# Late turns of a convolution, attention and expert kernel: scatters in one piece, earlier late routing, and half of the late expert weights issued by ScalarE

## The chip, the cores and the metric

One core of one Trainium2 chip. The metric is the device time of one execution, in microseconds (us). The five engines are named as in the profile: PE (TensorE's matmuls; PEld its weight loads), DVE (VectorE), ACT (ScalarE), POOL (GpSimd) and SP (SyncE); a q behind a name (SPq, ACTq) is that engine's queue, when it issues DMAs.

## The reference

A tokenizer, one attention layer and one expert layer, in fp32, for 128 batches:

```python
h = layernorm(x)                                    # x: 128 batches of 128 x 64 x 3
h = relu(conv(layernorm(relu(conv(h, 5x3))), 5x2))
h = relu(conv(layernorm(h), 5x2))                   # 256 output channels
tokens = layernorm(h as 128 x 128) @ out_w + out_b  # 128 tokens of 64 numbers
x = concat(tokens, txt)                             # 205 tokens a batch
x = x + mlstm(rmsnorm-like(x))                      # gated attention, 64 wide
for each token: the 2 best of 16 experts, softmax of the two logits
    y += gate * (gelu(x @ w1[e] + b1[e]) @ w2[e] + b2[e])   # 64 -> 128 -> 64
out = layernorm(x + y) * gamma + beta
```

## The kernel before

The 128 batches are 16 groups of 8. A group is also a **segment** of 1,640 tokens for the expert layer: 13 columns of up to 128 tokens, with two experts each, so 26 rows of indices. The kernel is written by hand for five engines; each runs its own list of instructions and waits on semaphores. The outer loop has 22 **turns** (`t`), each with 12 **places** (`k`) at which an engine does a piece of expert work between its other work. In turn t run, side by side: conv 1 and conv 2 of group t, conv 3 of group t-1, the tokens and the first half of the attention of group t-2, the rest of the attention of t-3, and the expert layer of the groups before. A convolution is 128x512 matmuls in three passes (f16 halves: high x high, high x low, low x high), issued from L1499. Its input is made in two halves: ACT makes the high half (`high`, L1102, instruction at L1106), then POOL the low half, the rest that the high half left (`low`, L1381, instruction at L1385). After LayerNorm on DVE (L764, L765) PE can't begin a convolution before `low` is done.

The expert layer of a segment goes like this:

- **Save.** `save` (L562) writes the group's rows and logits to DRAM (`tok_dram`), `load_segment` (L570) fetches the logits back in another layout, `load_rows` (L619) the token rows.
- **Route.** DVE: `choose` (L881) picks the two experts, PE sums the counts (`count`, L1581), DVE: `take_offsets` (L909) and `assign` (L915) turn them into slots. `routed_at(t, last)` says which segment is routed in turn t, early (`last` False, at place 2 and 3) or at the end of the turn. Before, only segment 15 is routed at the end of a turn (18).
- **Scatter.** POOL writes the tokens to their experts' slots with 26 indirect DMAs (`scatter`, L1427, L1438), one instruction for each index column. A segment has 11 slots of 4 tiles of 128 rows; a tile has one expert.
- **Steps.** 176 slots. For each: SP loads the tile (`load_tile`, L632), SP loads the weights of its four tiles' experts, 4 DMAs with the expert's number read into a register (`load_experts`, L549), PE multiplies (L1599), transposes the next tile (L1604) and multiplies the result of the one before (L1610); ACT evicts (`evict`, L1242, L1246, L1251), DVE adds the bias (L952), SP stores the result (`store_result`, L639). Until the last turns a step has room between two other pieces of PE work; from turn 17 on the steps are most of what PE has.
- **Gather and close.** POOL gathers each token's two results with 26 indirect DMAs (`gather`, L1441, L1455). `close_first` (L954) weighs and adds them to the attention's output that SP fetched into `stream` (`load_stream`, L646), ACT takes the root (`close_root`, L1088), `close_last` (L971) finishes the LayerNorm, SP stores it (`store_chunk`, L654).

`plan` (L46) sets ahead of time in which turn, place and POOL gap each of these stands. POOL has four gaps a turn, A to D, between its four pieces of low-half work: conv 3's first input (`act3`), conv 2's (`act2`), the next group's conv 1 (`act1`, called low 0 below; conv 2's low 1), and conv 3's second piece (`res`). `room` is how many of the indirect DMAs go in each gap: 26 gathers in gap A (after `act3`), 20 scatters in gap B (between low 1 and low 0) and the last 6 in gap C (after low 0). `move_rows` (L1458) issues them.

The late expert weights (slots 157 to 175) are already shared: SP issues the DMAs of tiles 0 and 1, ACT those of 2 and 3.

## Time and profile before

| | |
|---|---|
| runs of the kernel | 2139.93, 2141.57, 2148.96 us; median 2141.57 |
| the profiled execution | 2144.14 us, its span 2142.3 us |
| granted clock over the span | 0.88 of full |
| PE busy | 1786.1 us (83%) |
| DVE / ACT / POOL busy | 1390.6 / 1226.3 / 1143.1 us |
| POOL's low halves of 3 convolutions | 183.0 us |
| POOL's scatters, gathers | 473.9 us (416), 408.8 us (390) |

Turns are told from PE's first conv 1 matmul: turn 4 begins at 328.6, turn 5 at 421.2, turn 6 at 540.1, turn 14 at 1430.2, turn 15 at 1541.9 us; turn 16 (no conv 1 or 2 any more) from about 1650, turn 17 from about 1753, turn 18 from about 1863, the last expert step ends at 2066.6. "Granted clock" is the share of TensorE's full clock that it had: 1.00 is 2.4 GHz, 0.50 is 1.2 GHz. In a timeline row the idle time before an instruction and what ended it stand in brackets; "issue" means that nothing in the trace shows what.

### The profile page before, as it was taken

The numbers are of one execution on the slowest core, as the hardware profiler recorded it, in microseconds if no ns is written. First come the engines' busy times: TensorE is split into PE (matmuls) and PEld (weight loads), VectorE is DVE, ScalarE is ACT, GpSimd is POOL, SyncE is SP. The second block draws the span as 40 slices with busy tenths as digits, with TensorE's granted clock in tenths as the row PEclk, the third lists the DMA queues.
The fourth block names the chain that finished last, engine by engine and source line by source line (L and its number), as shares of the span: only waits on it lengthen the run. The fifth ranks groups of instructions, "written<-read, shape, count | busy, mean of one in ns | idle before, by whom it ended". The sixth has DMA issues, their size and how long they took to land.

```text
span 2142.3 us, 33122 instructions
## 1 busy us (share of the span) xinstructions
PE 1786.1 (83%) x9872; PEld 1048.9 (49%) x9872; DVE 1390.6 (65%) x3080; ACT 1226.3 (57%) x2741; POOL 1143.1 (53%) x1036
## 2 busy tenths in 40 slices
PE   3689889899989999999999999999999876864540
PEld 1234444455555555555555555555555554554440
DVE  3343667746678787778787868686877574644232
ACT  2335574648585767676767667676666555442220
POOL 3110111705565757575757575766666677176534
PEclk9899999979999999999999999999998877665555
DMA  4000010224354535354444454545454555567531
GB/s 163 15 18 18 1 46 1 71 74 133 101 146 106 152 105 154 103 143 120 133 124 133 119 139 111 143 113 142 119 134 115 139 140 141 149 162 194 143 89 27
DMA packets 330963, 234.59 MB, mean 110 GB/s; under 512 B 122848, under 2 KB 315232, under 8 KB 330656
## 3 DMA queue, kind: packets, MB, share of 16 engines
q1 hardware_dynamic: 295352, 199.49, 33.4%
q0 software_dynamic: 26624, 26.93, 5.2%
q10 hardware_dynamic: 8808, 6.05, 1.0%
q8 instruction: 79, 1.29, 0.3%
q14 instruction: 100, 0.82, 0.1%
HBM read 169.67 MB, written 62.66 MB: 108 GB/s over the span
## 4 chain that ended last, share of the span: by engine, by line
POOL 43%; issue 37%; PE 9%; DVE 6%; ACT 2%; DMA 2%; SPq 1%; POOLq 0%; ACTq 0%
POOL xs_dram L1438 18%; POOL got L1455 15%; POOL act L1385 8%; PE conv_bank L1499 2%; PE double L1610 2%; POOL res L1385 2%; PE double L1599 2%; ACT x_room L1099 1%; PE double L1604 1%; DVE stats L747 1%; DMA x_tile<-xs_dram 1%; DVE full L764 0%; PE double L1560 0%; SPq L559 0%; DVE full L765 0%
## 5 line engine op out<-in xcount | busy, mean ns | idle before, releaser
L1499 PE MATMUL conv_bank<-act,w_hi 128*128 128x512 f16 x2400 | 739.0, 390 | 61.7 <-POOL act L1385 45.0
L1438 POOL DMA_INDIRECT xs_dram<-rows,slot x416 | 473.9, 1139 | 134.3 <-issue 125.9
L1455 POOL DMA_INDIRECT got<-es_dram,slot x390 | 408.8, 1048 | 187.0 <-issue 115.5
L1385 POOL TENSOR_TENSOR act<-full,act 128x512 f16<-128x512 f32 x128 | 183.0, 1455 | 602.5 <-ACT act L1106 602.5
L1499 PE MATMUL conv_bank<-act,w_lo 128*128 128x512 f16 x1200 | 466.1, 388 | 0.0
L1499 PEld LDWEIGHTS conv_bank<-act,w_hi 128*128 128x128 f16 x2400 | 235.2, 100 | 359.1 <-issue 93.3
L1499 PEld LDWEIGHTS conv_bank<-act,w_lo 128*128 128x128 f16 x1200 | 119.0, 99 | 152.6 <-issue 12.8
L1599 PE MATMUL double<-xT,expert 64*128 64x128 f32 x1216 | 119.9, 320 | 83.5 <-issue 37.0
L1242 ACT ACTIVATE xT<-double 128x256 f32<-128x256 f32 x176 | 66.4, 377 | 206.8 <-PE double L1610 181.9
L1610 PE MATMUL double<-expert,hid 128*128 128x64 f32 x1216 | 171.6, 289 | 5.7 <-ACT hid L1246 5.7
L1246 ACT ACTIVATE hid<-double,expert 128x128 f32<-128x128 f32 x608 | 172.5, 372 | 4.0 <-issue 4.0
L1610 PEld LDWEIGHTS double<-expert,hid 128*128 128x128 f32 x1216 | 165.5, 211 | 8.2 <-issue 6.5
L1599 PEld LDWEIGHTS double<-xT,expert 64*128 64x128 f32 x1216 | 89.0, 205 | 148.3 <-issue 101.3
L1119 ACT ACTIVATE x_room<-conv_bank,cb 128x512 f32<-128x512 f32 x48 | 33.0, 687 | 210.0 <-PE conv_bank L1499 205.2
L952 DVE TENSOR_TENSOR o_tile<-o_tile,expert 128x256 f32<-128x256 f32 x152 | 72.4, 478 | 121.3 <-ACT o_tile L1251 121.2
L1099 ACT ACTIVATE x_room<-x_room,shift,rstd 128x192 f32<-128x192 f32 x256 | 128.7, 599 | 6.6 <-DVE shift L759 6.6
L747 DVE BATCH_NORM_STATS2 stats<-x_room 128x6 f32<-128x192 f32 x256 | 77.1, 375 | 63.7 <-ACT x_room L1119 54.3
L1604 PE MATMUL double<-ident,x_tile 128*128 128x128 f32 x352 | 87.4, 335 | 31.9 <-DMA x_tile<-xs_dram 31.9
L764 DVE TENSOR_TENSOR full<-x_room,gam 128x1536 f32<-128x1536 f32 x32 | 64.2, 2007 | 66.0 <-ACT x_room L1099 66.0
L1085 ACT ACTIVATE lnv<-var,eps 128x8 f32<-128x8 f32 x64 | 19.3, 301 | 152.8 <-DVE var L753 152.8
L1099 ACT ACTIVATE h<-h,shift,rstd 128x128 f32<-128x128 f32 x256 | 101.8, 492 | 0.2 <-DVE shift L759 0.2
L765 DVE TENSOR_TENSOR full<-full,bet 128x1536 f32<-128x1536 f32 (+1 forms) x64 | 96.2, 1503 | 2.2
(264 smaller groups left out, 3411.6 us busy)
## 6 DMA issues: line engine op xcount, KB each, us to landing
expert<-in_experts SPq DMA_DIRECT2D x598, 128.5 KB
x_tile<-xs_dram SPq DMA_DIRECT2D x176, 128.0 KB
es_dram<-o_tile SPq DMA_DIRECT2D x176, 128.0 KB
x_room<-in_x SPq DMA_DIRECT2D x16, 768.0 KB, 4.5
stream<-tok_dram SPq DMA_DIRECT2D x16, 768.0 KB
tok_dram<-tm SPq DMA_DIRECT2D x15, 576.0 KB
xs_dram<-rows,slot POOLq DMA_INDIRECT x416
got<-es_dram,slot POOLq DMA_INDIRECT x390
```

What stands on the lines that cost most here:

```text
L747: last = dve.bn_stats(stats[k][:, b, :], source(k, b))
L765: dve.tensor_tensor(full_of(k), full_of(k), gains(k, bet), ALU.add).then_inc(norm_ready[k], 1)
L952: dve.tensor_tensor(o[:, :, :], o[:, :, :], experts[WHICH[q]][:, :, 192:256], ALU.add).then_inc(expert_result_ready, 1)
L1099: last = act.activation(source(k, b), source(k, b), ACT.Identity, bias=shift[:, k, b:b + 1], scale=rstd[k][:, b:b + 1])
L1246: last = act.activation(hid[hidden % 2][:, n, :], tile[:, n % 2, 128 * (n // 2):128 * (n // 2) + 128], ACT.Relu, bias=experts[WHICH[hidden ...
L1385: last = pool.tensor_tensor(halves(k, 1)[:, w], full_of(k)[:, w], halves(k, 0)[:, w], ALU.subtract)
L1438: pool.indirect_dma_start(xs_dram[s.no % XR], bass.IndirectOffsetOnAxis(ap=slot[0:p, s.no % GR, m, col:col + 1], axis=0), rows[0:p, rows_a ...
L1455: pool.indirect_dma_start(got[BUFFER[c]][0:p, col - first, m, :], None, es_dram[s.no % ER][0:s.slots * QR], bass.IndirectOffsetOnAxis(ap=s ...
L1499: mm = pe.matmul(dst, wt[k][:, o:o + T], src[:, half, w_in, :, kh:kh + J], start=(n == 0), stop=(n == last_n))
L1599: mm = pe.matmul(tile[:, n % 2, at_:at_ + 128], wt[q, n, 0:128], xT[q, at_:at_ + 128], start=True, stop=True)
L1604: mm = pe.transpose(tile[:, 1, 256 + 128 * n:384 + 128 * n], x_tiles[turned_ % XRING][:, 2 * n:2 * n + 2, :].rearrange("p n f -> p (n f)") ...
L1610: mm = pe.matmul(tile[:, 0, 256 + 64 * n:320 + 64 * n], hid[result % 2][:, n, :], experts[WHICH[result]][:, n, 128:192], start=True, stop= ...
```

## The change

It has these parts:

1. `room` is (26, 26, 0, 0): all 26 scatters of a segment go in gap B, between low 1 and low 0; gap C is empty.
2. `routed_at`: segments 13 and 14 are routed at the end of turns 16 and 17, as 15 at the end of 18, and not early in turns 17 and 18. Their scatters go in the last gap of those turns. The plan then puts the steps of slots 143 and on earlier: slot 143 in turn 17 at place 9 instead of turn 18 at place 0. There are 191 steps instead of 195, and turn 20 has 4 instead of 12.
3. Weights of slots 143 to 175 are loaded from place 0 of the turn after routing, half of them by ACT: 66 weight DMAs on ACT instead of 38.
4. A result is stored at the place after its step if the next step's place is later. The last one leaves in turn 20, not in turn 21 behind `store_chunk` and `load_stream`.
5. `save` and `load_segment` are issued by ACT in turns 16, 17 and 18 (before: in 18), after `turned_copy`.
6. `forget` is split: ACT reads its PSUM tile (`forget_read`) ahead of `high(1)`, and takes exp and log after.
7. `turned_copy` moves ahead of `close_root`; `gate_exp` ahead of `log_den`; on DVE `take_offsets` moves behind `weigh`, and `assign` behind `norm_gains(3)`.
8. `load_stream` follows the store of the chunk before at place 4 (before: behind `load_x`), and waits for `chunk_done`. The output is made in `y_square` and stored from there, so `close_first` waits for the store of the chunk before ahead of its square.

```diff
-                room = (26, 20, 6, 0)[gap] if t < NG else 26
+                room = (26, 26, 0, 0)[gap] if t < NG else 26
...
-                    while room > 1 and seg_scatter < len(segs) and (segs[seg_scatter].routed - (segs[seg_scatter].routed == NG + 3),
-                                                                    3 if segs[seg_scatter].routed == NG + 3 else 1) <= (t, gap):
+                    while room > 1 and seg_scatter < len(segs) and ((segs[seg_scatter].routed - 1, 3) if segs[seg_scatter].routed > NG
+                                                                    else (segs[seg_scatter].routed, 1)) <= (t, gap):
...
-            weight = after(None, routed * PLACES + (6 if routed < NG + 3 else 0) + q - seg_of_slot[q].slot0)
+            weight = after(None, routed * PLACES + (0 if routed > NG else 6) + q - seg_of_slot[q].slot0)
...
-            if weight[0] >= (NG + 2) * PLACES + 9:
+            if weight[0] >= (NG + 1) * PLACES:
                 act_weights.setdefault(weight[0], []).append(q)
...
-            moved.setdefault(step_place.get(k + 1, out_place[q] + 1), []).append((k + 1, 1, q))
+            at = min(step_place.get(k + 1, out_place[q] + 1), out_place[q] + 1)
+            moved.setdefault(at, []).append((k + 1 if at == step_place.get(k + 1) else -1, 1, q))
...
-            return [s for s in SEGS if (s.routed == t + 1 == NG + 3 if last else s.routed == t < NG + 3)]
+            return [s for s in SEGS if (s.routed == t + 1 > NG if last else s.routed == t <= NG)]
...
             def load_stream(c):
-                if c:
-                    sp.wait_ge(chunk_stored, streamed(c - 1))
+                wait(sp, chunk_done, c)
...
+                if (t, 1) in CLOSE:
+                    load_stream(CLOSE[t, 1])
                 expert_rows(t, 5)
                 if on(t + 1):
                     load_x(t + 1)
-                if (t, 1) in CLOSE:
-                    load_stream(CLOSE[t, 1])
...
-                dve.tensor_tensor(y, y, stream[:, 0:n, D_:2 * D_], ALU.add).then_inc(chunk_done, 1)
+                dve.tensor_tensor(y_square[:, 0:n], y, stream[:, 0:n, D_:2 * D_], ALU.add).then_inc(chunk_done, 1)
...
+                if on(t - 2):
+                    forget_read(t - 2)
                 if on(t):
                     high(1, t, conv_done[2], t * 2)
                 if on(t - 2):
-                    forget(t - 2)
+                    forget_log(t - 2)
...
-                if t == NG + 2:
-                    save(act, NG - 1)
+                if on(t - 3) and t >= NG:
+                    save(act, t - 3)
                     for s in routed_at(t, True):
                         load_segment(act, s)
```

POOL before, in the turn that gathers segment 3, one of the bulk (`act3<-full0` is conv 3's first input, `act2` low 1, `act1` low 0; `res` conv 3's second piece; xN is a count of equal instructions):

```order
L1385 TENSOR_TENSOR act3<-full0,act3 128x8x64 x2
L1455 DMA got<-es_dram3,slot 128x64 x24
L1455 DMA got<-es_dram3,slot 104x64 x2
L1385 TENSOR_TENSOR act2<-full1,act2 128x8x64 x3
L1438 DMA xs_dram2<-rows,slot 5632x64 x20
L1385 TENSOR_TENSOR act1<-full0,act1 128x8x64 x3
L1438 DMA xs_dram2<-rows,slot 5632x64 x6
L1385 TENSOR_TENSOR res<-full1,res 128x8x64 x2
```

And the same turn in the changed kernel:

```order
L1393 TENSOR_TENSOR act3<-full0,act3 128x8x64 x2
L1463 DMA got<-es_dram3,slot 128x64 x24
L1463 DMA got<-es_dram3,slot 104x64 x2
L1393 TENSOR_TENSOR act2<-full1,act2 128x8x64 x3
L1446 DMA xs_dram2<-rows,slot 5632x64 x26
L1393 TENSOR_TENSOR act1<-full0,act1 128x8x64 x3
L1393 TENSOR_TENSOR res<-full1,res 128x8x64 x2
```

Six scatters have moved from behind low 0 to ahead of it; this holds in every turn with a scatter up to 14.

POOL at the end of the program, before, from conv 3's last `res` on (es_dram5 holds the results of segment 11, es_dram3 of 15; xs_dram1, 2 and 0 are scattered from segments 13, 14 and 15):

```order
L1385 TENSOR_TENSOR res<-full1,res 128x8x64 x2
L1455 DMA got<-es_dram5,slot 128x64 x24
L1455 DMA got<-es_dram5,slot 104x64 x2
L1438 DMA xs_dram1<-rows,slot 5632x64 x26
L1455 DMA got<-es_dram0,slot 128x64 x24
L1455 DMA got<-es_dram0,slot 104x64 x2
L1438 DMA xs_dram2<-rows,slot 5632x64 x26
L1438 DMA xs_dram0<-rows,slot 5632x64 x26
L1455 DMA got<-es_dram1,slot 128x64 x24
```

And in the changed kernel:

```order
L1393 TENSOR_TENSOR res<-full1,res 128x8x64 x2
L1446 DMA xs_dram1<-rows,slot 5632x64 x26
L1463 DMA got<-es_dram5,slot 128x64 x24
L1463 DMA got<-es_dram5,slot 104x64 x2
L1446 DMA xs_dram2<-rows,slot 5632x64 x26
L1463 DMA got<-es_dram0,slot 128x64 x24
L1463 DMA got<-es_dram0,slot 104x64 x2
L1446 DMA xs_dram0<-rows,slot 5632x64 x26
L1463 DMA got<-es_dram1,slot 128x64 x24
```

The scatters of segments 13 and 14 each stand one gather of 26 earlier; the scatter of 15 now has two gathers and not a scatter just ahead of it.

ACT at the end of turn 16, in the changed kernel (`tm` are the token rows to save, `xT`, `hid` and `o_tile` the expert steps' evictions); before, the two rows of `tm` are followed at once by `xT`, since SP issued the four DMAs:

```order
L1228 ACTIVATE tm0<-double1 128x8x16
L1228 ACTIVATE tm1<-double1 77x8x16
L568 DMA tok_dram<-tm0 128x8x144
L569 DMA tok_dram<-tm1 77x8x144
L576 DMA wide0<-tok_dram 128x12x16
L576 DMA wide0<-tok_dram 104x16
L1248 ACTIVATE xT<-double2 128x256
```

The four DMAs stand between the copies and the evictions of the steps after place 8, and the two of `wide0` wait for the landing of the two of `tok_dram`.

## Rows read from the trace of the kernel before

**Rows 1.** The page, the chain that ended last: share of the span by engine.

```profile
POOL 43%; issue 37%; PE 9%; DVE 6%; ACT 2%; DMA 2%; SPq 1%; POOLq 0%; ACTq 0%
```

**Rows 2.** Windows: stretch, length, busy us (instructions) of PE, PEld, DVE, ACT, POOL; granted clock; DMA share; GB/s.

```profile
1430.00:1541.00 111.00, 103.66 (x613) 59.83 (x611) 87.37 (x191) 74.98 (x170) 73.12 (x63) 0.97 0.47 128
...
1850.00:1950.00 100.00, 59.59 (x312) 42.94 (x312) 61.21 (x157) 32.19 (x92) 57.86 (x56) 0.62 0.59 156
1950.00:2050.00 100.00, 62.41 (x328) 55.05 (x329) 24.40 (x34) 31.40 (x112) 65.68 (x66) 0.50 0.62 171
```

**Rows 3.** Waits: engine, line, releaser; us in total, times, longest.

```profile
POOL act L1385 <- ACT act L1106: 602.5, 47, 39.8
...
DVE stream L962 <- DMA stream<-tok_dram: 44.3, 9, 5.9
```

**Rows 4.** Timeline of POOL in turn 14: start, duration, what, idle before.

```profile
1491.43 4.14 POOL L1385 TENSOR_TENSOR act<-full,act 128x512 f16<-128x512 f32 x3 [2.89 <-ACT act L1106]
1495.74 1.02 POOL L1438 DMA_INDIRECT xs_dram<-rows,slot  x1 [0.17 <-issue]
...
1523.77 1.51 POOL L1438 DMA_INDIRECT xs_dram<-rows,slot  x1 [0.30 <-issue]
1528.91 5.93 POOL L1385 TENSOR_TENSOR act<-full,act 128x512 f16<-128x512 f32 x3 [3.63 <-ACT act L1106]
```

**Rows 5.** Timeline of PE: conv 1 of turns 6 and 14, its end in 14, conv 1 of 15.

```profile
540.06 0.59 PE L1499 MATMUL conv_bank<-act,w_hi 128*128 128x512 f16 x2
...
1430.17 0.59 PE L1499 MATMUL conv_bank<-act,w_hi 128*128 128x512 f16 x2
...
1471.87 1.54 PE L1523 MATMUL double<-arena,average 128*128 128x410 f32 x4
...
1541.91 0.59 PE L1499 MATMUL conv_bank<-act,w_hi 128*128 128x512 f16 x2
```

**Rows 6.** Timeline of ACT in turn 14, around the high halves of conv 2.

```profile
1489.65 1.70 ACT L1106 ACTIVATE act<-full 128x512 f16<-128x512 f32 x3
1491.21 0.97 ACT L1170 ACTIVATE arena<-double,acol 128x820 f32<-128x820 f32 x1
...
1493.05 0.89 ACT L1172 ACTIVATE arena<-arena 128x820 f32<-128x820 f32 x1
```

**Rows 7.** Timeline of POOL in turn 18: scatters of segments 14 and 15.

```profile
1902.76 1.01 POOL L1438 DMA_INDIRECT xs_dram<-rows,slot  x1 [0.30 <-issue]
...
1934.42 1.18 POOL L1438 DMA_INDIRECT xs_dram<-rows,slot  x1 [0.30 <-issue]
1943.91 1.31 POOL L1438 DMA_INDIRECT xs_dram<-rows,slot  x1 [8.31 <-DMA rows<-tok_dram]
```

**Rows 8.** Timeline of POOL at the end of turn 4: the low halves of conv 1.

```profile
416.69 4.49 POOL L1385 TENSOR_TENSOR act<-full,act 128x512 f16<-128x512 f32 x3
```

**Rows 9.** Timeline of PE in turn 4, and conv 1 of turn 5.

```profile
408.84 1.06 PE L1534 MATMUL double<-arena 64*128 64x205 f32 x4 [6.07 <-DVE st L832]
...
421.24 0.61 PE L1499 MATMUL conv_bank<-act,w_hi 128*128 128x512 f16 x2 [0.67 <-POOL act L1385]
```

**Rows 10.** Windows after two pauses of PE in turns 3 and 4.

```profile
409.00:413.00 4.00, 4.00 (x15) 1.89 (x16) 3.93 (x7) 4.00 (x11) 3.39 (x3) 0.50 0.06 18
430.00:454.00 24.00, 21.82 (x106) 12.21 (x107) 8.64 (x22) 11.13 (x26) 1.81 (x2) 0.51 0.36 99
```

**Rows 11.** Timeline of PE in turn 17: a wait for expert weights.

```profile
1800.42 1.23 PE L1599 MATMUL double<-xT,expert 64*128 64x128 f32 x8 [6.16 <-DMA expert<-in_experts]
```

**Rows 12.** Timeline of ACT in turn 18: after save and load_segment.

```profile
1921.36 0.38 ACT L1242 ACTIVATE xT<-double 128x256 f32<-128x256 f32 x1 [7.94 <-issue]
```

**Rows 13.** Timeline of POOL to the end of the program.

```profile
1980.18 1.18 POOL L1455 DMA_INDIRECT got<-es_dram,slot  x1 [0.30 <-DMA es_dram<-o_tile]
...
2027.65 0.96 POOL L1455 DMA_INDIRECT st<-es_dram,slot  x1 [14.74 <-DMA es_dram<-o_tile]
...
2090.98 0.95 POOL L1455 DMA_INDIRECT got<-es_dram,slot  x1 [29.74 <-DMA es_dram<-o_tile]
```

More of the change, by code:

```diff
@@ L620, in load_rows @@
                 z = rows_before(s)
+                sp.wait_ge(tokens_saved, 32 * (s.last + 1))
                 if z:
@@ L657, in store_chunk @@
                 for p, l_, h_ in pieces(s, lo, hi):
-                    sp.dma_start(token_rows(out_rows, s, p, l_, h_), stream[0:p, l_ - lo:h_ - lo, 0:D_]).then_inc(chunk_stored, 16)
+                    sp.dma_start(token_rows(out_rows, s, p, l_, h_), y_square[0:p, l_ - lo:h_ - lo, :]).then_inc(chunk_stored, 16)
             ROWS_AT = {}
@@ L694, in _ @@
                 expert_rows(t, 8)
-                if on(t - 3) and t < NG + 2:
+                if on(t - 3) and t < NG:
                     save(sp, t - 3)
@@ L699, in _ @@
                 for s in SEGS:
-                    if s.routed - 1 == t and t < NG + 2:
+                    if s.routed - 1 == t and t < NG:
                         load_segment(sp, s)
@@ L1058, in _ @@
                 bias_results(t, 10)
-                for s in routed_at(t, True):
-                    take_offsets(s)
-                    assign(s)
                 if on(t - 2):
@@ L1065, in _ @@
                     weigh(t - 2)
+                for s in routed_at(t, True):
+                    take_offsets(s)
                 if on(t - 1):
                     norm_gains(3, t - 1, norm_lo_ready[1], t + 1 if on(t) else NG)
+                for s in routed_at(t, True):
+                    assign(s)
                 bias_results(t, 11)
@@ L1166, in square_h, with forget_read @@
                 act.activation(A["sq_b"], A["h"], ACT.Square).then_inc(out_squares_ready, 1)
-            def forget(g):
+            def forget_read(g):
                 act.wait_ge(filled["f"], g + 1)
@@ L1357, in _ @@
                     relu(2, t, 1)
+                for s in routed_at(t, True):
+                    gate_exp(s)
                 if on(t - 2):
                     log_den(t - 2)
-                for s in routed_at(t, True):
-                    gate_exp(s)
                 evict(t, 11)
```

7 lines of the change are left out of this document (5 added, 2 removed).

## The prediction

> **What bounds the kernel now.** I read the windows first, then the waits, then the timelines of POOL and PE at the same place in several turns, and last the end of the program. Two stages with different limits come out.
>
> In the bulk, turns 6 to 14, PE is busy 103.7 us of 111 at a granted clock of 0.97 [rows 2]: PE bounds. Its turns take (1541.91 - 540.06) / 9 = 111.3 us from one conv 1 to the next [rows 5]. POOL mostly waits for ACT's high halves [rows 3], so the chain that ended last gives it 43% [rows 1] without POOL being short of time in the mean. What counts is one place: low 0, the low half of the next group's conv 1. In turn 14 it ends at 1528.91 + 5.93 = 1534.8, and PE starts on it at 1541.9 [rows 4, 5]. So low 0 has 7.1 us in hand.
>
> In the late turns PE has too little to do and each engine waits for another: PE is busy 60 of 100 us, at 0.62 and 0.50 of the clock [rows 2]. From the scatter of segment 15, begun at 1943.9 [rows 7], to the end of the span, 2142.3, pass 198.4 us. POOL pauses in them for 14.7 us ahead of segment 14's gather and 29.7 us ahead of 15's, for stores of results [rows 13].
>
> **Part 1: six scatters ahead of low 0.** I follow the loop from conv 1 to the next conv 1 through POOL, in turn 14: the row behind conv 1's last matmul starts at 1471.87, so conv 1 with what stands between its parts takes 41.7 us; from there to low 1, over relu, LayerNorm on DVE and ACT's high half, it is 1491.43 - 1471.87 = 19.6 us [rows 4, 5]. The split of `forget` (part 6) puts its two reads ahead of `high(1)`: ACT took 1493.05 - 1491.21 = 1.8 us for them [rows 6]; the high half comes so much later. Low 1 then takes 5.7 us, between 4.1 (turn 14) and 5.9 (low 0 there). The 26 scatters: 20 took 1525.28 - 1495.74 = 29.5 us in turn 14, 1.48 each, which makes 38.4 for 26 [rows 4]; segment 14's 26, with less beside them, took 1935.6 - 1902.8 = 32.8 [rows 7]. I take 37.5, since the load in the bulk stays, with 0.6 for the steps between. Low 0 is then started at once (POOL's pause of 3.6 us ahead of it goes, as its high half is made by then), for 4.8 us, between 4.5 (turn 4 [rows 8]) and 5.9 (turn 14). Sum: 41.7 + 19.6 + 1.8 + 5.7 + 37.5 + 0.6 + 4.8 = 111.7 us; ends 109 to 113.
>
> PE by itself would be quicker than today: part 6 frees PE's wait for that PSUM tile, part 7 frees one for ACT's `tm`, 1.6 us each by my estimate from PE's idle of 111 - 103.7 = 7.3 in turn 14 [rows 2], and part 8 takes up to 5.9 us (44.3 in nine times) from DVE, which waits for `stream` every turn [rows 3]. That would make some 106. So PE would now wait for low 0 at each conv 1, about 5 us. Such a wait has a second price. After a pause of 6.1 us at 408.8 [rows 9] PE had 0.50 of the clock for the next 4 us and, [rows 10], did in them the work of 2; so 2 us a turn, between 0 and 3.4. Turn: 111.7 + 2 = 113.7, against 111.3. Over nine turns that is +21; turn 4, whose conv 1 of turn 5 already waited 0.67 us for low 0 [rows 9], takes the whole 6 scatters, +9; turn 5 lost much to 24 us at half clock [rows 10] behind a late x tile, which now comes earlier, -8. Bulk: **+22**, between -10 and +35.
>
> The Trainium skill, SBUF — State Buffer, "Who interferes with whom", says that VectorE and GpSimd take a shared pair of ports as an exclusive lock, so that a POOL operation can be stretched by what DVE does beside it. Low 0 at 4.5 and 5.9 us for equal work agrees, and by that rule a POOL that runs while DVE waits for PE would be quicker by itself; this is the second rival below.
>
> **Parts 2, 3, 5, 7: the late turns up to segment 15's scatter.** The places of the new order, and what they add or take ahead of that scatter:
>
> - Turn 16: ACT issues `save`, waits for its landing and issues `load_segment`. In turn 18 that held ACT for 7.9 us [rows 12]; some lies beside PE's work: +6.4. `assign` of 13 ahead of the steps there and the closing of its chunk: +7.2.
> - Turn 17: weights of slot 143 on are needed earlier, while SP issues its DMAs without pause. PE waited 6.2 us once already [rows 11], and now more slots come in the same turn; half of them go to ACT: +10.7 by my estimate (between 4 and 15; one and three quarters of that wait). ACT's `save`: +5. Steps of turn 18 that now stand here: +3. `assign` of 14: +6.9. Gone: the early `choose` and `assign` of 13 and their wait: -13.2. Together +12.4.
> - Turn 18: early routing of 14 gone, -9; four steps more ahead of the count, of which half is in PE's waits, +10. About +1.
>
> Scatter 15 starts about **27 us later** (15 to 40). ACT's weight DMAs, 28 more, stand in front of its evictions; I count 1.1 us for each pair net in the term of turn 17, not again.
>
> By the Trainium skill (Trainium Kernel Development and Optimization, Key Constraints) issuing DMAs from several engines saves only the sequencers' issue time, as they share the DMA engines. With the DMA share at 0.59 and 0.62 here [rows 2] those engines have room, so it would be the issue time that PE waits for, and the term could come out at nothing; if the transfers themselves were late, part 3 would gain nothing and the whole 15 stay.
>
> **Parts 2 and 4: behind it.** Before: 198.4 us. Now only 4 expert steps stand in turn 20 and the last result is stored right after its step, not in turn 21 behind two transfers that wait for a chunk. POOL then should run through: scatter 15 in 36 (1980.18 - 1943.91 = 36.3, with the step to the next [rows 7, 13]), gather 13 in 33, gather 14 in 33.6, and from the start of gather 15 to the end of the span 2142.3 - 2090.98 = 51.3, as before [rows 13]. The gather's 33 is below the 36 of the scatters, and POOL's rows between 1980.18 and 2027.65 - 14.74 = 2012.91 are just that gather: 32.7. Sum: 36 + 33 + 33.6 + 51.3 = 154; gain **44**. What covers PE here: the last steps must be done before gather 14 ends; I put the last result about 3 us ahead of that, so this cover is thin. Net of the 27: **-17**, between -35 and 0.
>
> **Part 8.** `load_stream` no longer waits behind `load_x`: DVE's waits of up to 5.9 us go [rows 3]. While low 0 holds PE, they are worth nothing. `close_first`'s new wait for a store, queued half a turn earlier, costs nothing; behind it on DVE would stand the gates of the next attention.
>
> **Sum.** +22 - 17 = +5: 2142.3 + 5 = 2147 for the span, 1.8 more for the execution as before, 2149; the profiled run lay 2.6 us over the median, so the forecast is **2147 us** (0.3% above 2141.6). A change of this kernel under 0.5%, 10.7 us, can't be told from none; so: no change.
>
> **The rivals.**
>
> 1. *Slower: the clock.* After each wait at conv 1 PE runs at half clock not for 4 us but for 8 or 10 (it was 24 at 430 to 454 [rows 10]); the cost is 4 to 5 a turn instead of 2. This is decided from the moment that low 0 ends later than PE reaches conv 1, so as soon as the loop exceeds PE's own 106 or so. Turn 116.2 to 116.7: 9 x 5.2 + 9 = +56, -8, -17: 2173. For: that stretch. Against: after the pause of 6.1 us, the size that I expect, it was 4. Chance 0.22.
> 2. *Faster: POOL speeds up while DVE waits.* Scatters at 36.0, low pieces at 4.5 each, so 41.7 + 19.6 + 1.8 + 4.5 + 36 + 0.6 + 4.5 = 108.7, and with waits of 2 to 3 us no loss of clock. 9 x -2.6 = -23, turns 4 and 5 at 0, late -17: 2102; with half of it 2122. For: low 0 at 4.5, segment 14's scatters at 32.8. Against: in the bulk DVE keeps its 87 us of 111 [rows 2]. Chance 0.18.
> 3. *Faster: the slack only is used up.* The gaps that go come back as others, PE's turn stays 111.3 with low 0 just in time: bulk 0 to +4, late -17: 2127. Chance 0.18.
> 4. *The late gain is eaten.* The last result is later than gather 14's end, or segment 15 starts 40 us later: bulk +22, late 0: 2164. Chance 0.14.
>
> The forecast itself has 0.28, its own range 2136 to 2158.
>
> **Range and chances.** 2112 to 2175 leaves out half of rival 2, and half of rival 1. Faster by more than 0.5% (under 2130.9): rival 2, two thirds of rival 3: 0.30. Slower (over 2152.3): rivals 1 and 4, less what of them falls below, with a part of the forecast's own range: 0.35. Within: 0.35.
>
> **What the profile of the changed kernel would show.** Right: in turns 6 to 14, PE's conv 1 has an idle of 3 to 6 us ahead of it, released by POOL's low half; 26 scatters in a row take 36 to 38.5 us; the turn is 112.5 to 115; a window of 4 us after the wait has a clock near half. ACT's gap ahead of `xT` in turns 16 and 17 is 6 to 8 us. Scatter 15 starts between 1985 and 2010, and gathers 13, 14 and 15 follow each other with no pause over 3 us. Wrong: turns at 109 or less with no wait for low 0, a pause ahead of gather 15, or scatter 15 that starts no later than now relative to turn 16.

## The result, and the profile after

The changed kernel takes 2120.07 us (median of 4 runs, 2114.96 to 2126.31), the kernel before beside it 2140.75. The ratio of the runs is 0.987, 95% interval 0.983 to 0.991: **faster by 1.3%**. The forecast was 2147 us, no change. The time lies in the range of 2112 to 2175 by luck: turns 4 to 14 missed their forecast by 42 us one way, the late turns by 23 us the other way. No change was forecast, and the gain is clear of its interval.

The two profiled executions, cut at conv 1 of turns 4, 6 and 15:

| stretch | before | after | difference | forecast |
|---|---|---|---|---|
| to conv 1 of turn 4 | 328.6 | 321.7 | -6.9 | 0 |
| turns 4 and 5 | 211.5 | 209.7 | -1.8 | +1 |
| turns 6 to 14 | 1001.9 | 983.5 | **-18.3** | **+21** |
| from turn 15 to the end of the span | 600.4 | 606.2 | **+5.8** | **-17** |
| span | 2142.3 | 2121.1 | -21.2 | +5 |

I told nothing apart in the first stretch. Its 6.9 us are a third of the difference of the spans, and they are not all the change's: in three variants of the changed kernel that do not differ from it there, this stretch took 321.8, 327.0 and 327.3 us.

On the page, the chain that ended last (answers to [rows 1]):

```profile
POOL 43%; issue 36%; PE 9%; DVE 6%; ACT 2%; DMA 2%; SPq 1%; ACTq 0%; POOLq 0%; DVEq 0%
```

It is as before, to a per cent, and hides all that changed. One turn of the bulk, turn 14 before [rows 2] and here turn 14 from its conv 1 on; columns as there:

```profile
1405.79:1514.90 109.11, 104.90 (x617) 60.67 (x618) 86.55 (x191) 75.47 (x172) 70.46 (x62) 0.97 0.48 130
```

109.1 us instead of 111.7, at the same clock, with nearly the same work on PE. POOL at the place of [rows 4], in the same turn:

```profile
1468.96 1.29 POOL L1393 TENSOR_TENSOR act<-full,act 128x512 f16<-128x512 f32 x1 [4.71 <-ACT act L1110]
1473.29 1.81 POOL L1446 DMA_INDIRECT xs_dram<-rows,slot  x1 [0.17 <-issue]
...
1510.65 0.99 POOL L1446 DMA_INDIRECT xs_dram<-rows,slot  x1 [0.30 <-issue]
1511.67 1.10 POOL L1393 TENSOR_TENSOR act<-full,act 128x512 f16<-128x512 f32 x1
```

Low 1, 26 scatters, low 0, with no pause between them: 1511.67 - 1473.29 = 38.4 us for the scatters with the steps between. PE at conv 1, the place of [rows 5]:

```profile
1405.79 0.60 PE L1507 MATMUL conv_bank<-act,w_hi 128*128 128x512 f16 x2 [0.45 <-POOL act L1393]
...
1514.90 0.60 PE L1507 MATMUL conv_bank<-act,w_hi 128*128 128x512 f16 x2 [0.40 <-POOL act L1393]
```

PE does wait for low 0 at each conv 1, as forecast, but not for 5 us: it is 8.7 and 4.5 us at conv 1 of turns 5 and 6, then 1.6 at turns 7 and 8, falling to 0.4 at turn 15. What stayed as it was is PE's idle of 2.5 us ahead of the last scores, for `st`, the masked scores that DVE makes:

```profile
1499.57 1.06 PE L1542 MATMUL double<-arena 64*128 64x205 f32 x4 [2.52 <-DVE st L833]
...
1499.57:1503.57 4.00, 4.00 (x20) 2.69 (x21) 3.93 (x7) 4.00 (x12) 3.09 (x4) 0.50 0.49 138
```

And DVE beside the last low half:

```profile
1508.25 1.22 DVE L766 TENSOR_TENSOR full<-full,bet 128x1024 f32<-128x1024 f32 x1
1515.19 0.42 DVE L953 TENSOR_TENSOR o_tile<-o_tile,expert 128x256 f32<-128x256 f32 x1 [5.72 <-ACT o_tile L1257]
```

From 1509.5 to 1515.2 DVE stands idle, and low 0 lies in that pause: it took 3.18 us, where before it took 5.93 with DVE at work beside it [rows 4]. But an idle DVE is not needed for 3.18. At the end of turn 5 of this kernel DVE had begun an addition just before low 0, and here it was DVE's instruction that was stretched, to 6.27 us, where the same one takes 0.42 above:

```profile
528.14 3.18 POOL L1393 TENSOR_TENSOR act<-full,act 128x512 f16<-128x512 f32 x3
527.56 6.27 DVE L953 TENSOR_TENSOR o_tile<-o_tile,expert 128x256 f32<-128x256 f32 x1 [2.86 <-ACT o_tile L1257]
```

The end of the program on POOL, the places of [rows 7, 13]:

```profile
1947.79 1.00 POOL L1446 DMA_INDIRECT xs_dram<-rows,slot  x1 [19.48 <-DVE slot L937]
...
1984.66 0.99 POOL L1463 DMA_INDIRECT got<-es_dram,slot  x1 [0.30 <-issue]
...
2033.68 0.96 POOL L1463 DMA_INDIRECT got<-es_dram,slot  x1 [16.70 <-DVE stream L964]
...
2053.96 0.94 POOL L1463 DMA_INDIRECT got<-es_dram,slot  x1 [0.30 <-DMA es_dram<-o_tile]
...
2067.78 0.96 POOL L1463 DMA_INDIRECT st<-es_dram,slot  x1 [0.30 <-issue]
...
2102.27 0.98 POOL L1463 DMA_INDIRECT st<-es_dram,slot  x1 [0.31 <-issue]
```

The scatter of segment 15 (scatter 15 below) starts 432.9 us behind conv 1 of turn 15, before 402.0: 30.9 later. From there to the end of the span it takes 173.3 us instead of 198.4. The 29.7 us ahead of gather 15 are gone, and so are the 14.7 ahead of gather 14; but in the second one's place stand 16.7 us that were not there: gather 14 waits for a line of DVE, in `close_first` of chunk 13, which frees the buffer.

### The profile page after: what moved, and what is told of

Read it like the earlier page. It is cut to its first block, busy times and chain, and to the rows that moved or that the text cites. A ratio compares the mean times of both kernels' runs of the same rounds, so it can differ in the third digit from the quotient of the medians.

```text
span 2121.1 us, 33160 instructions
## 1 busy us (share of the span) xinstructions
PE 1767.6 (83%) x9872; PEld 1037.5 (49%) x9872; DVE 1388.5 (65%) x3080; ACT 1223.4 (58%) x2741; POOL 1121.9 (53%) x1036
## 4 chain that ended last, share of the span: by engine, by line
POOL 43%; issue 36%; PE 9%; DVE 6%; ACT 2%; DMA 2%; SPq 1%; ACTq 0%; POOLq 0%; DVEq 0%
POOL xs_dram L1446 20%; POOL got L1463 13%; POOL act L1393 6%; PE conv_bank L1507 3%; PE double L1618 2%; POOL res L1393 2%; PE double L1607 1%; PE double L1531 1%; POOL st L1463 1%; ACT x_room L1103 1%; PE double L1612 1%; DVE stats L748 1%; DMA x_tile<-xs_dram 1%; DVE full L765 1%; DMA xs_dram<-rows,slot 0%
## 5 line engine op out<-in xcount | busy, mean ns | idle before, releaser
L1446 POOL DMA_INDIRECT xs_dram<-rows,slot x416 | 483.4, 1162 | 192.8 <-issue 125.1
L1463 POOL DMA_INDIRECT got<-es_dram,slot x390 | 403.8, 1035 | 133.7 <-issue 116.3
L1393 POOL TENSOR_TENSOR act<-full,act 128x512 f16<-128x512 f32 x128 | 156.9, 1252 | 591.7 <-ACT act L1110 591.4
L1618 PE MATMUL double<-expert,hid 128*128 128x64 f32 x1216 | 167.0, 284 | 2.9 <-ACT hid L1252 2.9
```

The lines of the kernel that those rows point to most:

```text
L1393: last = pool.tensor_tensor(halves(k, 1)[:, w], full_of(k)[:, w], halves(k, 0)[:, w], ALU.subtract)
L1446: pool.indirect_dma_start(xs_dram[s.no % XR], bass.IndirectOffsetOnAxis(ap=slot[0:p, s.no % GR, m, col:col + 1], axis=0), rows[0:p, rows_a ...
L1463: pool.indirect_dma_start(got[BUFFER[c]][0:p, col - first, m, :], None, es_dram[s.no % ER][0:s.slots * QR], bass.IndirectOffsetOnAxis(ap=s ...
L1618: mm = pe.matmul(tile[:, 0, 256 + 64 * n:320 + 64 * n], hid[result % 2][:, n, :], experts[WHICH[result]][:, n, 128:192], start=True, stop= ...
```

## The experiments

Times are medians; a ratio is to the kernel before, measured beside it. "Behind turn 15" is the time from its conv 1 to the end of the profiled span.

**Part 1 undone in the changed kernel.**

```diff
-                room = (26, 26, 0, 0)[gap] if t < NG else 26
+                room = (26, 20, 6, 0)[gap] if t < NG else 26
```

> The changed kernel with part 1 alone undone (20 scatters ahead of low 0, 6 behind it). Theory A: the bulk's gain comes from ACT's new order (parts 6 and 7), and part 1 only holds PE a little, 0.7 us a turn at conv 1 as the trace of the changed kernel shows; so turns 6 to 14 take 108.3 us instead of 109.0, no wait for low 0, and the time falls by about 7 us to 2113 (with the late part unchanged). Theory B: scattering in one piece is itself the gain, since x tiles come earlier and every turn becomes equal; then turns go back to 110.5 or more with idle of several us for x tiles, and the time rises to 2135 or more.

2104.27 us, 0.982 (0.979 to 0.985). Two of its turns:

```profile
1276.73:1384.82 108.09, 104.37 (x620) 60.63 (x618) 88.06 (x191) 75.57 (x173) 72.18 (x64) 0.97 0.48 132
1384.82:1491.78 106.96, 103.29 (x620) 60.40 (x617) 88.00 (x191) 75.51 (x173) 70.63 (x62) 0.98 0.49 132
```

From turn 8 on the turns alternate between 108.1 and 107.0; turns 7 to 14 were all 109.0 to 109.1 in the changed kernel. At conv 1 of turn 6 and later PE does not wait for low 0. Theory A holds, and by more than it said: part 1 costs 16 us by the medians. The two profiles differ by 25 us: 7.6, 3.1 and 3.4 in turns 4, 5 and 6, 1.5 in each of turns 7 to 14 and 2.0 behind turn 15, less 2.5 ahead of turn 4. They differ by more than the medians because the profiled execution of this kernel was the shortest of its four (2097.78). Low 0 here, with DVE at work:

```profile
1480.08 0.96 POOL L1446 DMA_INDIRECT xs_dram<-rows,slot  x1 [0.30 <-issue]
1481.05 1.85 POOL L1393 TENSOR_TENSOR act<-full,act 128x512 f16<-128x512 f32 x1
1486.10 2.13 POOL L1446 DMA_INDIRECT xs_dram<-rows,slot  x1 [0.15 <-issue]
```

**Part 1 alone in the kernel before**, the same line the other way round.

> The kernel before with part 1 alone (all 26 scatters between low 1 and low 0). Theory A: the loop over POOL is 61.2 + 4.1 + 0.2 + 38.4 + 3.2 to 5.9 = 107 to 110 us, under PE's 111.3, so low 0 is just in time and turns stay at 111 us: 2138 to 2145. Theory B: turns fall to 109 us by this part alone, 2120. My forecast's sum for this part: 109.9 us a turn by the loop, no slower than PE.

2128.20 us, 0.993 (0.990 to 0.996), between the two theories. It helped here. Turns 6 to 14 take 110.4 us in the mean, turns 4 and 5 207.0 together. In the kernel before, PE waited in turn 5 for an x tile, and turn 5 took 118.8:

```profile
432.18 0.66 PE L1604 MATMUL double<-ident,x_tile 128*128 128x128 f32 x2 [4.22 <-DMA x_tile<-xs_dram]
```

With part 1 alone no bulk turn waits for an x tile; by the order of the instructions this is because the last 6 scatters, which the segment's first tile waits for, are issued ahead of a low half. Turn 5 takes 107.7, turn 4 99.3 instead of 92.7. So the same line gains 14 us in one kernel and costs 16 in the other: theory B of the run before, that x tiles come earlier, had the mechanism that I had missed. Theory A of this run had the loop right, as low 0 is in time from turn 6 on, but not the turns, which are 0.9 us shorter than 111.3.

Low 0 was not late in turn 14 here, with 2.6 us to spare ahead of conv 1, and DVE was at work, and yet it took 3.18 us. DVE's instruction beside it took 3.59, where the others of this line take about 1.0:

```profile
1520.65 3.18 POOL L1385 TENSOR_TENSOR act<-full,act 128x512 f16<-128x512 f32 x3
1521.12 3.59 DVE L811 TENSOR_TENSOR arena<-arena 128x820 f32<-128x820 f32 x1
```

**ACT's order alone** (parts 6 and the first half of 7).

```diff
...
-                if on(t):
-                    high(1, t, conv_done[2], t * 2)
-                if on(t - 2):
-                    forget(t - 2)
+                if on(t - 2):
+                    forget_read(t - 2)
+                if on(t):
+                    high(1, t, conv_done[2], t * 2)
+                if on(t - 2):
+                    forget_log(t - 2)
...
-                if (t, 1) in CLOSE and on(t):
-                    close_root(CLOSE[t, 1])
                 if on(t - 3):
                     turned_copy(t - 3)
+                if (t, 1) in CLOSE and on(t):
+                    close_root(CLOSE[t, 1])
```

> The kernel before with ACT's reordering alone: the reads of forget ahead of the high half of conv 2, turned_copy ahead of close_root. Theory A: PE's idle of 1.6 us behind L1171 and of 0.8 to 1.6 us behind L1218 goes, turns 6 to 14 take 108 to 109 us instead of 111.3: about 20 us off, 2120. Theory B: turns stay at 111 us, since PE's gaps come back elsewhere: 2140.

2127.82 us, 0.993 (0.990 to 0.995). Turns 6 to 14 take 110.4 in the mean, between 109.0 and 112.1: 0.9 a turn, not 2 to 3. PE's idles for the PSUM tile and for `tm` are gone, but others stand instead, in turn 9 this one, in turn 14 one of 3.7 us:

```profile
941.95 2.19 PE L1527 MATMUL double<-arena,w_proj_o 128*128 128x410 f32 x4 [2.50 <-ACT o_tile L1253]
```

Theory A was two or three times too high. The idle for `st` is 0.9 us here, or none.

**Part 8 alone** (`load_stream` behind the store, output in `y_square`).

```diff
-                if c:
-                    sp.wait_ge(chunk_stored, streamed(c - 1))
+                wait(sp, chunk_done, c)
...
+                if (t, 1) in CLOSE:
+                    load_stream(CLOSE[t, 1])
                 expert_rows(t, 5)
                 if on(t + 1):
                     load_x(t + 1)
-                if (t, 1) in CLOSE:
-                    load_stream(CLOSE[t, 1])
...
```

> The kernel before with part 8 alone (stream loaded right behind the store of the chunk before, output made in y_square). DVE's waits for stream of 4 to 6 us a turn go. Theory D: DVE's lateness is half of what makes PE's turns uneven (its idle for L833's st and for x tiles), so the turns of 6 to 14 fall from 111.3 to about 109.5, 16 us off: 2125. ACT's order alone gave 110.4 a turn and the two with part 1 undone 107.5, so what is left for this part is between 0 (they only act together) and 2.9 a turn. Theory N: DVE's wait is hidden, as I counted it at nothing; turns 111, 2141.

2120.57 us, 0.986 (0.980 to 0.992): alone as much as the whole change. Turns 6 to 14 take 108.4 in the mean, less than the 109.5 of theory D. Two turns, and 20 us of the longer one:

```profile
1302.94:1408.59 105.65, 101.88 (x620) 59.41 (x618) 88.51 (x191) 75.30 (x172) 71.74 (x61) 1.00 0.49 134
1078.36:1195.22 116.86, 111.00 (x619) 63.70 (x617) 87.95 (x192) 75.55 (x172) 73.51 (x63) 0.91 0.45 122
1087.08:1107.08 20.00, 20.00 (x109) 11.93 (x110) 7.14 (x19) 9.06 (x22) 0.00 (x0) 0.53 0.35 98
```

The first is as short as turns get in this study, at the full clock throughout. Before, the last scores of a turn began after a pause of 2.5 us for DVE's mask, and here after 1.1:

```profile
1527.80 0.72 PE L1534 MATMUL double<-arena 64*128 64x205 f32 x2 [2.54 <-DVE st L832]
```

```profile
1396.67 0.62 PE L1535 MATMUL double<-arena 64*128 64x205 f32 x4 [1.09 <-DVE st L831]
```

What PE's clock was behind the two:

```profile
1527.80:1531.80 4.00, 4.00 (x20) 2.69 (x21) 3.97 (x6) 4.00 (x12) 2.88 (x2) 0.50 0.45 121
```

```profile
1396.67:1400.67 4.00, 4.00 (x28) 2.38 (x29) 3.96 (x6) 4.00 (x13) 3.59 (x4) 1.00 0.45 131
```

So in the kernel before DVE's 5.4 us for `stream` had reached PE twice over. One way is ACT's `tm`, which stood behind `close_root` and so behind DVE's closing:

```profile
1506.27 0.72 PE L1599 MATMUL double<-xT,expert 64*128 64x128 f32 x8 [1.61 <-ACT tm L1218]
```

The other is 1.4 of the 2.5 us for the mask, behind which the clock was 0.50 for 4 us. Only the first of them is gone in the changed kernel, where the mask's idle is 2.5 us in each turn from 6 to 14, followed by 0.50 of the clock for 4 us in turn 14. There part 8 stands beside the split of `forget`, and so it is in the four kernels below that have both and the old room; with one of the two alone the idle is 0.9 or 1.1. Why the two together bring it back, I did not find. The third row of the windows is the price of the other thing, a late x tile:

```profile
1087.08 0.41 PE L1605 MATMUL double<-ident,x_tile 128*128 128x128 f32 x2 [2.01 <-DMA x_tile<-xs_dram]
```

A pause of 2.0 us, and then 0.53 of the clock over 20 us: turn 116.9. Turn 5 had the like (4.2 us of pause, then 0.50; turn 118.8). Turn 6 had a pause of 2.1 us at the same place, then 0.91, and took 111.1. The changed kernel without part 8 I did not run, so what this part is worth inside it is not shown.

**Gather 14 in the other buffer**, in the changed kernel.

```diff
-                            buffer[c] = 1 if (t, gap) >= (NG + 4, 0) and c and buffer[c - 1] == 0 else 0
+                            buffer[c] = 1 if c == len(chunks) - 2 else 0
...
-                if c < len(chunks) and c in gathered_at and gathered_at[c] < (t, pos) and (pos or t > NG + 3):
+                if c < len(chunks) and c in gathered_at and gathered_at[c] < (t, pos) and (pos or t > NG + 4):
```

> The changed kernel with gather 14 in the second buffer and gather 15 in the first (before the change it was so too; in the changed kernel 14 waits 16.7 us for the buffer that close_first of chunk 13 frees). Theory A: gather 14 starts right behind 13 and is done at 2050 instead of 2067; gather 15 then starts behind the last result's store, about 2054, so the end comes 13 us earlier: 2107. Theory C: the last result is later by itself or close_first of 13 blocks gather 15 as it blocked 14; 0 to 4 us off.

2109.73 us, 0.984 (0.980 to 0.987); 592.7 us behind turn 15 instead of 606.2. Gather 14 follows at once on POOL:

```profile
2017.01 0.96 POOL L1463 DMA_INDIRECT st<-es_dram,slot  x1 [0.30 <-issue]
```

The second edit only keeps the closing of chunk 14 at its place. Theory A, with 10 us of its 13 in the medians. This is where a good part of the late gain had gone.

**Part 4 alone in the kernel before.**

```diff
-            moved.setdefault(step_place.get(k + 1, out_place[q] + 1), []).append((k + 1, 1, q))
+            at = min(step_place.get(k + 1, out_place[q] + 1), out_place[q] + 1)
+            moved.setdefault(at, []).append((k + 1 if at == step_place.get(k + 1) else -1, 1, q))
```

> The kernel before with part 4 alone (the last result of the last segment is stored right behind its step). Gather 15 waited 29.7 us for this store; the last result is ready at 2067.5, gather 14 ends at 2061. Theory: gather 15 starts at about 2070 instead of 2091: 20 us off, 2121. Rival: the store of the last result was not all that was late, SP still stands in store_chunk or load_stream before it; 0 to 5 us off, 2137 to 2141.

2144.11 us, 0.999 (0.997 to 1.002): nothing. Gather 15 still waited:

```profile
2087.69 0.95 POOL L1456 DMA_INDIRECT got<-es_dram,slot  x1 [29.46 <-DMA es_dram<-o_tile]
```

The last step stands there at place 11 of turn 20, so "the place after" is still turn 21, behind `store_chunk` and `load_stream`. The rival was right. Part 4 moves two other stores here, those of slots 142 and 153. In the changed kernel it moves none: `plan` gives the same places with it and without it, the last step at place 3 of turn 20 and its store at place 4. It is part 2's earlier steps alone that get the store out.

**Both corrections of the changed kernel** (part 1 undone, the buffer turned).

> The changed kernel with part 1 undone and the second buffer for gather 14. If the two gains add, 16 and 10 us off 2120: 2094. If the late part is bound by something else than the buffer once POOL is earlier by 13 us: 2104.

2090.04 us, 0.974 (0.969 to 0.978): they add, as 2120 less 16 and 10 makes 2094; 591.1 us behind turn 15.

**Early routing: parts 2, 3 and 5 left out, and part 1; parts 4, 6, 8 and `turned_copy` ahead kept.**

```diff
-                room = (26, 26, 0, 0)[gap] if t < NG else 26
+                room = (26, 20, 6, 0)[gap] if t < NG else 26
...
-            return [s for s in SEGS if (s.routed == t + 1 > NG if last else s.routed == t <= NG)]
+            return [s for s in SEGS if (s.routed == t + 1 == NG + 3 if last else s.routed == t < NG + 3)]
...
-            weight = after(None, routed * PLACES + (0 if routed > NG else 6) + q - seg_of_slot[q].slot0)
+            weight = after(None, routed * PLACES + (6 if routed < NG + 3 else 0) + q - seg_of_slot[q].slot0)
...
-            if weight[0] >= (NG + 1) * PLACES:
+            if weight[0] >= (NG + 2) * PLACES + 9:
...
-                if on(t - 3) and t >= NG:
-                    save(act, t - 3)
+                if t == NG + 2:
+                    save(act, NG - 1)
...
```

> The kernel before with parts 4, 6, 8 and turned_copy ahead of close_root, but none of the late routing, of the earlier steps, of the weights on ACT and of the saves on ACT (parts 2, 3, 5), nor part 1. Bulk as with part 1 undone, conv 1 of turn 15 at about 1492. From there the kernel before took 600 us, of which part 4 takes 20: theory E (late routing is worth nothing or costs): 2072 + 2 = 2075. Theory L (the late parts gain what part 4 doesn't): behind turn 15 it takes 600, 2094 or more, above the version with both.

2095.69 us, 0.976 (0.972 to 0.980); 595.3 us behind turn 15. The rest of part 7 is out too. With the same bulk, the late parts as the change has them give 2104.27, at 604.3: they cost about 9 us, by the medians and by the profiles. That is theory E's sign, but the time is theory L's, because part 4 gave nothing here either: gather 15 waited 26.8 us. The cost goes away with the buffer: with it turned, the late parts take 591.1, 4 us less than early routing (2090.04 against 2095.69 in the medians, with intervals that overlap).

**The last result's store ahead of `store_chunk(14)`**, on the kernel above.

```diff
                 for k in (0, 1, 2, 3, 4):
-                    expert_rows(t, k)
+                    if (t, k) != (TURNS - 1, 0):
+                        expert_rows(t, k)
...
                 expert_rows(t, 11)
+                if t == TURNS - 2:
+                    expert_rows(t + 1, 0)
                 if (t, 1) in FINISH:
                     store_chunk(FINISH[t, 1])
```

> The kernel with early routing (2095.7) with the last result's store ahead of the store of chunk 14 and the loading of stream 15 on SP. There gather 15 waited 26.8 us, to 2036.3, while the last result was ready at about 2016. Theory: gather 15 starts at 2019, 17 us off: 2079, quicker than the changed kernel with part 1 undone and the buffer turned (2090.0), so the late parts 2, 3 and 5 are worth nothing. Rival: gather 15 waits for the buffer or for another store, 2090 or more.

2080.19 us, 0.971 (0.968 to 0.973), the fastest of the study; 575.9 us behind turn 15. Gather 15 waits only for the last result itself:

```profile
2025.07 1.11 POOL L1464 DMA_INDIRECT got<-es_dram,slot  x1 [8.83 <-DMA es_dram<-o_tile]
```

So a store moved ahead on SP's queue, worth 19.5 us here, gives more than the late routing, the earlier steps and ACT's weights brought at the end, without what they cost ahead of it. Against the version with both corrections (0.974) the intervals overlap; the profiles say 575.9 and 591.1 behind turn 15.

**Weights back to SP**, in the changed kernel.

```diff
-            if weight[0] >= (NG + 1) * PLACES:
+            if weight[0] >= (NG + 2) * PLACES + 9:
```

> The changed kernel with ACT's share of the expert weights back at the last 19 or so slots (SP issues all four DMAs of the slots from 143 to about 157). Theory S (issue time is what PE waits for in turn 17): PE's wait for weights there grows from 9.1 us to 15 or more, scatter 15 starts 4 to 10 us later behind turn 15; but the end depends on it in full, so 2125 to 2130. Theory N: SP has time enough, as the weights are asked for a turn earlier: within 3 us of 2120.

2138.06 us, 0.998 (0.996 to 1.000); 618.1 us behind turn 15, scatter 15 starts 446.7 behind it instead of 432.9. PE in turn 17:

```profile
1789.49 0.80 PE L1607 MATMUL double<-xT,expert 64*128 64x128 f32 x4 [5.24 <-DMA expert<-in_experts]
...
1799.87 0.80 PE L1607 MATMUL double<-xT,expert 64*128 64x128 f32 x4 [4.33 <-DMA expert<-in_experts]
...
1812.94 0.80 PE L1607 MATMUL double<-xT,expert 64*128 64x128 f32 x4 [9.63 <-DMA expert<-in_experts]
```

and in the changed kernel at the same place of the program:

```profile
1784.21 0.71 PE L1607 MATMUL double<-xT,expert 64*128 64x128 f32 x8 [0.80 <-DMA expert<-in_experts]
...
1795.21 0.80 PE L1607 MATMUL double<-xT,expert 64*128 64x128 f32 x4 [9.07 <-DMA expert<-in_experts]
```

19.2 us of waiting instead of 9.9, and a fourth wait of 1.3 at 1823.22. Theory S, and more than its 5 to 10 us: with the earlier steps, ACT's half is worth 12 us in the profiles and 18 in the medians. What it would bring with early routing, I did not run.

**Saves back to SP in turns 16 and 17**, in the changed kernel.

```diff
-                if on(t - 3) and t < NG:
+                if on(t - 3) and t < NG + 2:
                     save(sp, t - 3)
+                    if t >= NG:
+                        for s in routed_at(t, True):
+                            load_segment(sp, s)
...
-                if on(t - 3) and t >= NG:
+                if on(t - 3) and t == NG + 2:
                     save(act, t - 3)
```

> The changed kernel with save and load_segment of turns 16 and 17 back on SP, right behind one another. My forecast gave ACT's hold of 7.9 us there 6.4 and 5 us of the start of scatter 15. Theory P: scatter 15 starts about 11 us earlier behind turn 15, and the end comes 11 us earlier, 2109. Rival: SP, which issues weights and tiles in turn 17, is held instead for the landing, about 5 us each, so the tiles or weights come later by the same: 2117 to 2124.

2121.17 us, 0.990 (0.986 to 0.993), not told from the changed kernel. Scatter 15 starts 427.6 us behind turn 15, 5.3 earlier, and the end comes 6.4 earlier behind it. I had given ACT's hold 11.4; the profiles show half of that, the medians none. The time is the rival's, but not by its mechanism: PE's waits for weights in turn 17 did not grow, they were 7.9 us.

**`forget` whole again**, on the version with the store ahead.

```diff
-                if on(t - 2):
-                    forget_read(t - 2)
                 if on(t):
                     high(1, t, conv_done[2], t * 2)
                 if on(t - 2):
-                    forget_log(t - 2)
+                    forget(t - 2)
...
```

> The kernel with early routing and the store ahead (2080.2), with forget whole again behind the high half of conv 2 (part 6 undone; parts 8, 4 and turned_copy ahead of close_root stay). PE waits again 1.6 us for forget's PSUM tile in each turn, but its idle for st in front of the last scores was 1.1 us in the kernel with part 8 alone and 2.5 us with the split; after 2.5 us PE had 0.50 of the clock for 4 us, after 1.1 us the full clock, and turns took 105.7 to 107.2 instead of 107.5. Theory: part 6 costs 1 us or more a turn through that idle; turns 106, 2060 to 2070. Rival: single turns with an x tile 2 us late and half clock for 20 us come back (117 us, as one in nine had with part 8 alone), and eat it: 2078 to 2088.

2104.73 us, 0.977 (0.972 to 0.982), and the runs lie between 2083 and 2115: later than either theory said. The profile is that of the longest of the six executions (2115.16), so it shows what can happen in this kernel, not what the median holds. It has bulk turns between 105.7 and 111.2, but turns 5, 12 and 14 of 118 to 119 with an x tile 1.9 to 4.1 us late; part 8 alone, also without the split, had turns 5 and 11 like that. In the four kernels with the split, part 8 and the old room, no turn from 6 on had an x tile over 0.8 us late, and all of them were between 106.9 and 108.3. So the rival's kind of turn came back. That the split costs a short turn 1 to 2 us (105.7 against 107.0 and 108.1) and keeps the tiles in time fits these profiles; one long execution does not show it.

## Why the prediction was wrong, point by point

Three terms failed. The bulk, put at +22, came out at -20 from turn 4 to conv 1 of turn 15: POOL's loop took 109.0 us and not 111.7, as its two low halves took 4.16 and 3.18 us and not 5.7 and 4.8, and the 2 us for the clock did not come, as low 0 held PE for 1.6 to 0.4 us from turn 7 on and not for 5. Part 8, put at nothing, gives 2.9 us a turn alone; its share in the changed kernel stays open. The late gain, put at -17, came out at +5.8, because gather 14 waits 16.7 us for a buffer, a wait that the forecast did not have.

- **The loop over POOL** was the right loop, and its parts up to low 1 were met: low 1 starts 63.2 us behind conv 1 in turn 14 (41.7 + 19.6 + 1.8 = 63.1). Low 1 took 4.16 (forecast 5.7), the scatters 38.4 (37.5 and 0.6), low 0 3.18 (4.8). Turn 109.1 instead of 111.7. The sizes that failed are the two low halves: I had taken means of rows in which DVE was busy beside them. The Trainium skill (SBUF — State Buffer, "Who interferes with whom") has VectorE and GpSimd take a shared pair of ports as an exclusive lock. The rows agree, in both directions: low 0 took 3.18 with DVE idle and 4.90 and 5.93 beside DVE at work, and where it took 3.18 beside DVE at work, DVE's own instruction was stretched, to 6.27 and 3.59. So low 0 has a quick form where it is late and DVE waits, and also where DVE is the one held up (part 1 alone, turn 14, where it was not late); what decides between the two was not tested. A turn of 108.7 was my second rival, which I gave 0.18, with low 0 at 4.5. That its 2122 lies so near the time is luck, as it had -17 for the late turns.
- **The 2 us for the clock** were for a wait of 5 us that did not come. The price itself holds where there was such a wait, conv 1 of turns 5 and 6 of the changed kernel (8.7 and 4.5 us of idle): half clock for 4 us. At conv 1 of turn 7, behind 1.6 us, the clock is full:

```profile
421.86:425.86 4.00, 4.00 (x10) 1.47 (x11) 0.00 (x0) 0.00 (x0) 2.15 (x2) 0.50 0.44 129
531.38:535.38 4.00, 4.00 (x10) 1.47 (x11) 4.00 (x9) 0.00 (x0) 2.16 (x2) 0.50 0.21 69
...
642.82 0.39 PE L1507 MATMUL conv_bank<-act,w_hi 128*128 128x512 f16 x1 [1.64 <-POOL act L1393]
...
642.82:646.82 4.00, 4.00 (x19) 1.83 (x20) 3.90 (x14) 1.34 (x4) 2.29 (x2) 1.00 0.45 132
```

- **PE's own turn** I had put at 106; with nothing to wait for at conv 1 it is 107.0 to 108.2 (part 1 undone). So PE's turn and POOL's loop of 109.0 were within 2 us of each other, not 5.
- **Part 8 "worth nothing"** is the step that failed in kind. I had measured DVE's wait for `stream` and, in a sentence that rested on PE being held by low 0 for 5 us, counted it as hidden. Part 8 alone takes 2.9 us off each of turns 6 to 14 (111.3 to 108.4) and gives as much as the whole change; with ACT's order and the old room turns are 107.6, with ACT's order alone 110.4. In the changed kernel POOL's loop of 109.0 sets the turn from turn 7 on, and the part's share there was not run. The waits behind it in the kernel before ([rows 3] had the total) were PE's 1.6 us for `tm` and 1.4 of the 2.5 for the mask. I had read the first as ACT's order, and ACT's order alone does take it away too, but leaves 2.5 to 3.7 us for `o_tile` in its place.
- **Turns 4 and 5**: +9 and -8 forecast, +7.6 and -9.3 came. The x tile that was 4.2 us late in turn 5 was worth about 10 us: 118.8 before, 107.7 with part 1 alone. But it is not part 1's alone to take away. In three of the four kernels with the old room, the split and part 8, turn 5 had the tile 2.4 to 2.8 us late and took 106.5; in the fourth, with the store ahead, it was 4.2 us late and the turn 116.5, though this kernel and the one with early routing do not differ before turn 20. So part of this is chance.
- **Scatter 15 later by 27**: 30.9. Its terms are not all settled. Weights: I had +10.7 for PE's waits in turn 17; with ACT's half they are 9.9 us, where they had been 11.6 in all, so nothing was added, and without ACT's half scatter 15 starts 13.8 us later still. Saves on ACT: 5.3, not 11.4. Early routing, with all of parts 2, 3 and 5 out and the rest of part 7, starts scatter 15 401.0 us behind turn 15, so these parts together are the whole of the 31; what holds the other 25 I did not run apart, so its cause stays open. The forecast's terms for `choose`, `assign` and the moved steps had no row behind them, so that 27 came near 30.9 is partly luck.
- **The tail, -44**: -25.1. Scatter 15 36.6 (36), gather 13 32.3 (33), gather 14 33.8 (33.6), gather 15 and the rest 53.3 (51.3); of the missing 19, 17 are gather 14's wait for the first buffer, which `close_first` of chunk 13 frees on DVE, behind the bias additions of the steps. I had the order of POOL, in which gather 14 follows gather 13, and priced no wait for the buffer. The cover that I called thin, the last result ahead of gather 14's end, held: gather 15 waited for nothing, and with gather 14 in the other buffer, and so 16.7 us earlier, for 0.8 us.
- **The signs I named.** Met: 26 scatters in 38.4 us, and ACT's gaps ahead of `xT`, 7.9 and 8.1 us where 6 to 8 were forecast:

```profile
1706.20 0.38 ACT L1248 ACTIVATE xT<-double 128x256 f32<-128x256 f32 x1 [7.88 <-issue]
...
1826.22 0.39 ACT L1248 ACTIVATE xT<-double 128x256 f32<-128x256 f32 x1 [8.09 <-issue]
```

  Missed: turns of 112.5 to 115 us, an idle of 3 to 6 us at conv 1 with half clock behind it, scatter 15 at 1985 to 2010 us (1947.8), and no pause over 3 us between the last gathers.
- **Issue time.** The Trainium skill (Trainium Kernel Development and Optimization, Key Constraints) has it that several queues save only issue time. The runs agree: with SP issuing all of these weights PE waited 9.3 us more (19.2 against 9.9), and as it was on the path ACT's half was worth having.

## What to carry to other kernels

Price a wait of an engine that is not the bottleneck by who is queued behind it: 5 us of DVE per turn, which I had counted as hidden, reached PE by two routes, and to take them away was alone worth as much as the whole change. Before you reorder the end of a program to get a result out sooner, look at what stands in front of its store in the queue: one store moved did here more than late routing, earlier steps and shared weights together. And a part that helps alone may cost beside another that removes the same lateness: take each out of the finished kernel once.

## What the runs showed that I had not expected

A pause of PE of 2.0 us ahead of an x tile early in a turn was followed by 0.53 of the clock over 20 us, one of 6.1 us ahead of scores by 4 us at 0.50 [rows 9, 10], and one of 1.1 us by none. The length of the pause does not order them; what does was not found. The last kernel shows it in one execution, behind x tiles 1.99 and 2.07 us late at the same place of turns 12 and 13, which took 118.8 and 109.8 us:

```profile
1197.00:1217.00 20.00, 19.95 (x106) 12.55 (x108) 7.14 (x19) 8.42 (x20) 0.00 (x0) 0.51 0.35 98
1315.90:1335.90 20.00, 19.95 (x139) 11.76 (x140) 12.22 (x29) 12.54 (x28) 3.89 (x4) 0.91 0.38 106
```

Three instructions of POOL of one form took 3.18, 4.16, 4.90, 5.71 or 5.93 us by what DVE did beside them, and one addition of DVE 0.42 or 6.27 us by what POOL did.
